# Attention scores by 32 rows of TensorE, context loads behind the 1/deviation row, and self-attention's projection input a step ahead

**Profiler page.** One profiled execution on the slowest core, in us unless ns is written; L12 is line 12 of the kernel. 1 busy time (PEld: TensorE's weight loads), 2 busy tenths in 40 slices (PEclk: granted clock), 3 DMA queues, 4 the chain that ended last, 5 costly groups with the idle time before them and its releaser, 6 DMA issues.

```text
span 352.6 us, 8709 instructions
## 1 busy us (share of the span) xinstructions
PE 314.4 (89%) x2990; PEld 264.8 (75%) x3001; DVE 264.4 (75%) x736; ACT 223.4 (63%) x447; POOL 173.0 (49%) x214
## 2 busy tenths in 40 slices
PE   8899899999999978889898967569998999999991
PEld 4588788888878856667677745128998999999991
DVE  3598877878768886789899875977688788766730
ACT  2467668576587667474544664402598988999770
POOL 2667856427254163334433324641456866685423
PEclk9999999999999999999999998999999999999997
DMA  6925425144162003920000011003628866966122
GB/s 206 366 59 148 64 92 149 7 146 96 53 156 37 22 0 127 337 76 17 31 30 15 31 46 45 1 2 85 216 39 275 233 194 211 302 167 176 17 30 30
DMA packets 28175, 38.22 MB, mean 108 GB/s; under 512 B 5168, under 2 KB 21680, under 8 KB 28144
## 3 DMA queue, kind: packets, MB, share of 16 engines
q1 hardware_dynamic: 25168, 33.88, 31.3%
q0 software_dynamic: 2976, 3.93, 6.1%
HBM read 33.60 MB, written 4.21 MB: 107 GB/s over the span
## 4 chain that ended last, share of the span: by engine, by line
PE 47%; DVE 16%; issue 13%; ACT 11%; DMA 5%; POOL 5%; POOLq 1%; SPq 0%; ACTq 0%; DVEq 0%
ACT hid_h L1542 4%; ACT bank L1543 4%; PE bank L845 3%; PE bank L482 3%; PE bank L493 3%; DMA shared<-rstd_dram 3%; PE bank L846 3%; PE bank L847 3%; PE bank L505 3%; DVE over L1160 3%; PE bank L459 2%; PE bank L830 2%; PE bank L832 2%; PE bank L831 2%; PE bank L418 2%
## 5 line engine op out<-in xcount | busy, mean ns | idle before, releaser
L1751 POOL DMA_INDIRECT out<-y,tok_out x16 | 29.8, 1863 | 34.0 <-ACT y L1513 31.8
L845 PE MATMUL bank<-w_h,hid_h 128*128 128x256 f32 x128 | 37.4, 292 | 2.2 <-DVE hid_l L1237 2.2
L1237 DVE TENSOR_TENSOR hid_l<-bank,hid_h 128x512 fp32r<-128x512 f32 x32 | 22.1, 692 | 21.8 <-ACT bank L1543 21.7
L1542 ACT ACTIVATE hid_h<-bank,b 128x256 fp32r<-128x256 f32 x64 | 33.0, 515 | 6.0 <-PE bank L832 5.7
L1319 ACT ACTIVATE arena<-arena,nmx 128x256 f32<-128x256 f32 x64 | 29.1, 502 | 11.8 <-DVE nmx L954 11.7
L830 PE MATMUL bank<-exT_h,w_h 128*128 128x256 f32 x128 | 36.3, 283 | 0.0
L846 PE MATMUL bank<-w_l,hid_h 128*128 128x256 f32 x128 | 35.7, 279 | 0.0
L847 PE MATMUL bank<-w_h,hid_l 128*128 128x256 f32 x128 | 35.6, 279 | 0.0
L831 PE MATMUL bank<-exT_l,w_h 128*128 128x256 f32 x128 | 35.6, 278 | 0.0
L832 PE MATMUL bank<-exT_h,w_l 128*128 128x256 f32 x128 | 35.6, 278 | 0.0
L1543 ACT ACTIVATE bank<-bank,b 128x256 f32<-128x256 f32 x64 | 31.6, 494 | 0.0
(11 more groups left out here) (252 smaller groups left out, 969.7 us busy)
## 6 DMA issues: line engine op xcount, KB each, us to landing
shared<-in_w SPq DMA_DIRECT2D x16, 1024.0 KB, 9.0
shared<-in_ctxT SPq DMA_DIRECT2D x8, 512.0 KB, 7.1
shared<-in_ctx SPq DMA_DIRECT2D x8, 512.0 KB, 6.2
shared<-rstd_dram SPq DMA_DIRECT2D x7, 256.0 KB, 5.3
b<-in_b SPq DMA_DIRECT2D x8, 128.0 KB, 3.8
out<-x SPq DMA_DIRECT2D x8, 128.0 KB, 1.7
h_dram<-hh SPq DMA_DIRECT2D x8, 128.0 KB, 1.7
arena<-in_x SPq DMA_DIRECT2D x1, 640.0 KB, 8.8
```

Source lines behind the costliest of these rows:

```text
L845: mm(to, hid_h[:, f, cols], w2_h[u][:, f, :], start=(f == 0), stop=False)
L1237: v.tensor_tensor(hid_l[:, fs, :], bank[k][:, :].rearrange("p (f n) -> p f n", f=2), hid_h[:, fs, :].bitcast(FP32), ALU.subtract).then_inc ...
L1542: a.activation(hid_h[:, f, :], features, ACT.Gelu, bias=bias)
L1751: g.indirect_dma_start(out[:, :], bass.IndirectOffsetOnAxis(ap=tok_out[u][q][:, :], axis=0), y[u][q][:, :], None, compute_op=ALU.add).then ...
```

**Starting point.**

| | before |
|---|---|
| time, median of 3 runs (lowest, highest) | 355.62 us (355.0, 355.88) |
| the profiled execution: time, span | 354.45 us, 352.6 us |
| granted TensorE clock, mean over the span | 0.989 |
| TensorE matmul (PE) busy | 314.4 us, 89% |
| TensorE weight load (PEld) busy | 264.8 us, 75% |
| VectorE (DVE) busy | 264.4 us, 75% |
| ScalarE (ACT) busy | 223.4 us, 63% |
| GpSimd (POOL) busy | 173.0 us, 49% |
| chain that ended last, largest shares | PE 47%, DVE 16%, issue 13%, ACT 11%, DMA 5% |

**Reference program.**

```python
def xattn(Q, K, V):                        # Q (16, 64, 256), K = V = ctx (16, 256, 256)
    Qn, Kn = layernorm(Q), layernorm(K)
    q, k, v = Qn @ Wq, Kn @ Wk, V @ Wv     # 8 heads of 32
    A = softmax(clip(einsum('bqhd,bkhd->bhqk', q, k) / 16, -10000, 10000))
    O = layernorm(einsum('bhqk,bkhd->bqhd', A, v))
    return O + gelu(O @ Wo)

def attn(x):                               # 16 heads of 16
    q, k, v = split(x @ W_qkv + b_qkv)
    A = softmax(causal(einsum('bshd,bkhd->bhsk', q, k) / 4))
    return einsum('bhsk,bkhd->bshd', A, v) @ W_out + b_out

x = x + xattn(layernorm(x), ctx, ctx)
x = x + attn(layernorm(x))
x = x + ffn(layernorm(x))                  # each expert takes its top 256 tokens
```

**Patch.**

- Cross-attention scores: the queries are no longer block-diagonal (`qx`); each of the 8 heads has a matmul of its own per sequence, with 32 rows and 64 columns, 16 in one burst. The four row groups write to four banks (`SX`), two of which are those of the transposed probabilities, so the burst waits until these are read (`pT_set`). VectorE's two writes of `bdq` become one of `qx`, with half the elements in all. The second burst in the middle of the step is gone; the first waits for both halves of the keys.
- Self-attention scores: 16 matmuls with 32 rows, 64 columns and 128 moving columns (two heads) in place of 8 with 64 rows and 256 moving columns. The mask is added by 4 matmuls of 256 columns in place of 2 of 512. `bdk` has half the elements. The scores lie in four banks (`SA`).
- The loads of the context of pair m, from pair 3 on, wait until the 1/deviation row of pair m - 2 has landed.
- The order of the self-attention step: TensorE transposes z1 of pair n + 1 ahead of the scores of pair n and projects it right behind them; VectorE makes z1 of pair n + 2 in the step before; `z_ffn` moves between the two halves of the softmax's maximum; `attn_evac_v` goes ahead of `block_keys`; ScalarE evacuates the transposes of h and ao behind the exponentials. The transposes of h go to bank 7, but for the last three pairs.
- Constants, and the loads of the value and output weights and of the value bias, follow the new order of the heads, in more and smaller pieces: 18 transfers count for `sw_in` in place of 12. GpSimd no longer fills `head_scale`.

```diff
@@ -205,6 +206,12 @@
         S = [bank[0], bank[1]]
         R = [bank[2], bank[3]]
         PT = [bank[4], bank[5]]
+        SX = [bank[4], bank[5], bank[0], bank[1]]
+        SA = [wide[2], wide[0]]
         O = bank[6][:, 0:XH * (XD + 1)].rearrange("p (h e) -> p h e", h=XH)
...
@@ -269,6 +276,11 @@
         LG = bank[6][:, 3 * P:4 * P]
         X = bank[7]
+        def h_half(n):
+            return R[1] if isinstance(n, int) and n >= NT - 3 else X[:, D:2 * D]
         passed, half_set, idle_set = sem("passed"), sem("half_set"), sem("idle_set")
         block = ctx.enter_context(nc.Block())
...
@@ -294,7 +306,11 @@
         def _(sp):
             for s in (*x3_out, *h_out):
                 sp.sem_inc(s, 16)
-            def load_pair(m, u):
+            def load_pair(m, u, spread=None):
+                if spread is not None:
+                    sp.wait_ge(rstd_in[u], 16 * spread)
+                    alone(sp)
                 if isinstance(m, int):
                     src_T = t["ctxT"][:, m * 512:(m + 1) * 512]
                     src_N = t["ctx"][m * 512:(m + 1) * 512, :]
...
@@ -336,30 +352,31 @@
             sp.dma_start(x[:, FIRST:PAIRS, :], x_pairs[:, FIRST:PAIRS, :]).then_inc(x_in, 16)
             load_pair(2, 0)
             spread_rstd(1, 1)
-            load_pair(3, 1)
+            load_pair(3, 1, 1)
             spread_rstd(2, 0)
             sp.dma_start(b1[:, :, :], t["b1"]).then_inc(b1_in, 16)
             for i in range(1, 3):
-                load_pair(2 * i + 2, 0)
+                load_pair(2 * i + 2, 0, i)
                 spread_rstd(2 * i + 1, 1)
-                load_pair(2 * i + 3, 1)
+                load_pair(2 * i + 3, 1, i + 1)
                 spread_rstd(2 * i + 2, 0)
...
@@ -472,17 +489,19 @@
                     last = mm(to[:, 0:D], onT[:, c, :], wo[:, c, :], start=(c == 0), stop=(c == DK - 1))
                 last.then_inc(wo_mm, 1)
-            def scores(n, g):
-
-
-                at_least(pe, max_step, 8 * n + 4 * g - 1)
-                for b in range(2):
-                    for r in range(2):
-                        rows = slice(64 * r, 64 * r + 64)
-                        last = mm(S[r][:, b * SK:(b + 1) * SK], bdq[rows, g, b, :], kT[rows, g, b * SK:(b + 1) * SK],
-                                  start=True, stop=True)
-                        if b == 1:
-                            last.then_inc(s_mm, 1)
+            def scores(n):
+                at_least(pe, pT_set, 4 * n)
+                if not isinstance(n, int):
+                    alone(pe)
+                for g in range(2):
+                    for b in range(2):
+                        for i in range(4):
+                            rows = slice(32 * i, 32 * i + 32)
+                            last = mm(SX[i][64 * b:64 * b + 64, g * SK:(g + 1) * SK], qx[rows, g, 64 * b:64 * b + 64],
+                                      kT[rows, g, b * SK:(b + 1) * SK], start=True, stop=True)
+                            if g == 1 and b == 1:
+                                last.then_inc(s_mm, 1)
             def prob_transpose(n, p):
@@ -497,14 +516,14 @@
             def values(n, u):
                 at_least(pe, o_step, 5 * n - 3)
-                for h in range(XH):
-                    if h % 2 == 0:
-                        pe.wait_ge(pT_set, 4 * n + h // 2 + 1)
-                    for k in range(2):
-                        for b in range(2):
-                            last = mm(O[64 * b:64 * b + 64, h, :],
-                                      probT[:, 2 * (h // 2) + b, k, 64 * (h % 2):64 * (h % 2) + 64],
-                                      v1[u][:, 2 * b + k, h, :], start=(k == 0), stop=(k == 1))
+                for i in range(4):
+                    pe.wait_ge(pT_set, 4 * n + i + 1)
+                    for g in range(2):
+                        for k in range(2):
+                            for b in range(2):
+                                last = mm(O[64 * b:64 * b + 64, 4 * g + i, :],
+                                          probT[:, 2 * i + g, k, 64 * b:64 * b + 64],
+                                          v1[u][:, 2 * b + k, 4 * g + i, :], start=(k == 0), stop=(k == 1))
                 last.then_inc(pv_mm, 1)
             def xattn_first():
...
@@ -537,10 +556,9 @@
             def xattn_step(n, u, load, proj, post, ahead, second):
                 w = 1 - u
-                pe.wait_ge(k_set, 2 * n + 1)
+                pe.wait_ge(k_set, 2 * n + 2)
                 pe.wait_ge(q_set, n + 1)
-                scores(n, 0)
-                pe.wait_ge(k_set, 2 * n + 2)
+                scores(n)
                 if isinstance(n, int) and n == 0:
                     keys_values(0, 0, 1)
                 if proj:
...
@@ -593,16 +610,17 @@
                 pe.wait_ge(bdk_set, n + 1)
                 at_least(pe, amax_step, 4 * n)
                 pe.wait_ge(bdk_low_set, n + 1)
-                for r in range(2):
-                    mm(S[r][:, :], rep_id[:, :], causal[:, :, :], start=True, stop=False)
+                at_least(pe, apT_set, 2 * n)
+                for i in range(4):
+                    mm(SA[i // 2][:, i % 2, 0:4 * SQ], rep_id[:, :], causal[:, 0:4, :], start=True, stop=False)
                 for g in range(2):
                     for b in range(2):
-                        for r in range(2):
-                            rows = slice(64 * r, 64 * r + 64)
-                            last = mm(S[r][64 * b:64 * b + 64, 4 * SQ * g:4 * SQ * (g + 1)],
+                        for i in range(4):
+                            rows = slice(32 * i, 32 * i + 32)
+                            last = mm(SA[i // 2][64 * b:64 * b + 64, i % 2, 2 * SQ * g:2 * SQ * (g + 1)],
                                       sqT[rows, g, 64 * b:64 * b + 64], bdk[rows, g, b, :, :], start=False, stop=(g == 1))
-                            if g == 1 and b == 1:
+                            if g == 1 and b == 1 and i % 2 == 1:
                                 last.then_inc(as_mm, 1)
             def z1_transpose(m):
@@ -634,6 +652,9 @@
                     pe.wait_ge(wo_set, NT + 1)
                 else:
                     pe.wait_ge(x3_step, 4 * n - 3)
+                    if not isinstance(n, int) or n < NT - 2:
+                        pe.wait_ge(hT_set, n + 1)
                 for c in range(DK):
                     last = tr(X[:, c * P:(c + 1) * P], ao[:, c * P:(c + 1) * P], ident[:, :])
                 last.then_inc(aoT_mm, 1)
@@ -646,9 +667,9 @@
             def h_transpose(n, u):
                 pe.wait_ge(h_set, n + 1)
-                pe.wait_ge(bdk_set, min(n + 3, NT) if isinstance(n, int) else n + 3)
+                to = h_half(n)
                 for c in range(DK):
-                    last = tr(R[1][:, c * P:(c + 1) * P], hh[u][:, c * P:(c + 1) * P], ident[:, :])
+                    last = tr(to[:, c * P:(c + 1) * P], hh[u][:, c * P:(c + 1) * P], ident[:, :])
                 last.then_inc(hT_mm, 1)
             def gate_logits(n, norms):
...
@@ -699,20 +720,17 @@
                 if not proj:
                     attn_end(n, u)
                     return
+                z1_transpose(n + 1)
                 attn_scores(n)
+                qk_project(n + 1)
                 if second:
                     h_transpose(n - 2, u)
-                if proj:
-                    z1_transpose(n + 1)
+                prob_transpose_attn(n, 0)
+                v_project(n + 1)
                 if post:
                     ao_transpose(n - 1)
-                if proj:
-                    qk_project(n + 1)
                 if second:
                     gate_logits(n - 2, n)
-                prob_transpose_attn(n, 0)
-                if proj:
-                    v_project(n + 1)
                 prob_transpose_attn(n, 1)
                 if post:
                     ao_project(n - 1)
...
@@ -938,18 +956,14 @@
             def evac_q(m):
                 dve.wait_ge(q_mm, m + 1)
-
-                for j in range(2):
-                    last = v.tensor_scalar(bdq[:, :, :, 64 * j:64 * j + 64],
-                                           X[:, 0:D].rearrange("p (g b n) -> p g b n", g=2, b=2),
-                                           head_scale[:, j:j + 1], None, ALU.mult)
-                last.then_inc(q_set, 1)
+                v.tensor_scalar(qx[:, :, :], X[:, 0:D].rearrange("p (g n) -> p g n", g=2), XSCALE, None,
+                                ALU.mult).then_inc(q_set, 1)
             def row_max(n, p):
                 dve.wait_ge(s_mm, 4 * n + p + 1)
                 h = slice(2 * p, 2 * p + 2)
-                link(v.tensor_scalar(prob[:, h, :], S[p % 2][:, :].rearrange("p (j k) -> p j k", j=2),
+                link(v.tensor_scalar(prob[:, h, :], SX[p][:, :].rearrange("p (j k) -> p j k", j=2),
                                      CLIP, -CLIP, ALU.min, ALU.max), max_step, 8 * n + 2 * p + 1)
                 v.reduce_max(nmx[:, h], prob[:, h, :], AX.X, negate=True).then_inc(max_step, 1)
```

(86 more changed lines are left out.)

7 lines of the change are left out of this document (3 added, 4 removed).

**Predicted.** Cross-attention was taken as bound by TensorE; in self-attention VectorE and TensorE were both nearly full. About -7.5 us and -4 us, of which 0.5 us may stay unhidden, summed to -11 us: 344.6 us, range 340.5 to 350.0.

**Effect.** The edit saved 2.4% of the run time.

| | before | after |
|---|---|---|
| time, median | 355.33 us (4 runs, 355.0 to 355.88) | 346.94 us (4 runs, 346.18 to 351.59) |
| ratio | | 0.976, 95% interval 0.9727 to 0.9793 |
| the profiled execution: time, span | 354.45, 352.6 us | 347.18, 345.4 us |
| granted TensorE clock, mean over the span | 0.989 | 0.983 |
| PE / DVE / ACT / POOL busy | 314.4 / 264.4 / 223.4 / 173.0 us | 305.9 / 257.8 / 220.4 / 169.1 us |

The run of 351.59 us is a disturbed one and stands outside the ratio; the other three lie between 346.18 and 347.18 us. The kernel got faster by 2.4%, about 8.4 us, where 11 were forecast.

The account below looks back on a forecast made before the run.

Parts of the forecast that it names:

- The price of the burst: Cross-attention scores: the new burst of 32 passes takes 1.0 to 1.3 us in place of 2.12.
- the strongest case against it: Cross burst 2.2 us without more overlap, self-attention's burst doubled, waits added: about 359 us; chance of slower 0.04.
- a floor of issue: TensorE score passes: short passes cost at least 31 ns each, read from 64 passes in 1.99 us.
- 8 steps: Cross-attention: 0.8 to 1.1 us saved a step, nearly all reaching the end, about -7.5 us.
- The term that was counted as zero: Cross-attention's context loads: should keep the 1/deviation row from becoming the next wait; nothing counted for them.
- Self-attention's -4 us: Self-attention: 0.6 us saved in each of 7 steps, about -4 us, of which 0.5 us may stay unhidden.
- The scores were said to keep 1.09 us: Self-attention scores: twice the passes with half the columns meet the same floor, so about 1.09 us stays.
- The key writes: Self-attention, VectorE: two block-diagonal key writes a step, 477 ns, halved in size, 0.4 us a step off VectorE.
- The wait of TensorE for hh: Self-attention: TensorE idles 0.57 us for hh; 0.2 us a step comes off this wait.

**Why the prediction was right, and where it missed.**

**The forecast held: 346.9 us against 344.6, inside 340.5 to 350.0, on the side named.** The main cause is the one it gave: in cross-attention, which TensorE bounds, the scores of a step need one burst of 32 short passes, 1.05 us, where they needed two of 8 passes and 1.06 us each. But by itself the burst gained only about 2 us (355.33 to 353.34 us); most of the rest in cross-attention needs the gate on the context loads, by which they wait until the 1/deviation row has landed, and which the forecast counted at nothing. The gain is 2.4%: 5.8 us between the first cross-attention scores and the first self-attention scores (117.55 to 111.77 us), 1.9 us in self-attention (67.04 to 65.19), nothing behind it, by one trace of each kernel.

**The price of the burst was right, the reason for it was not.** The estimate was 1.0 to 1.3 us, by 31 to 40 ns a pass; measured were 33 ns, and the strongest case against it, passes that overlap no more than before and a burst of 2.2 us, did not come. But the 31 ns were taken for a floor of issue, and passes of 32 rows with half the moving columns took only 20 ns in self-attention's scores. So 33 ns is not that floor, and that the number fell into its range was in part luck. As an estimate, eight tiles side by side at the 215 ns of a full-array f32 pass would give 27 ns a pass; what makes the rest is not shown. With the long 64-row tiles put back into the one burst, it took 1.93 us and the kernel 350.28 us: the short tiles carry about 3.3 us of the 8.4 (3.75 us by the traces). The Trainium skill, in "TensorE: Matmul & The Clock Gate", section "Part 3: Packing small matmuls — row/col tiling", says that matmuls on different tiles of the array run at the same time and gives 3.07 times for four row tiles and 6.32 times for nine tiles. Here eight tiles of 32 rows and 64 columns gave 215 / 33 = 6.5 times, by the two pass times of the traces, which lies near those figures. That section also says that matmuls start and end in program order. That a busy tile holds up all matmuls behind it does not follow: with the same matmuls issued row group by row group, where I expected 3.4 us for this reason, the burst took 1.09 us.

**The step that failed in cross-attention: "8 steps".** The forecast took nearly 1 us in each of 8 steps, -7.5 us. Measured were -5.8. Steps 1 to 4 gave 1.0 to 1.2 us each. Step 0 gave nothing: its old second burst filled time in which TensorE now waits for exponentials, 0.32 and 0.66 us. Step 7 gave 0.14 us for the same reason, with waits of 0.36, 1.18 and 0.62 us for exponentials:

```profile
122.99 0.66 PE L512 MATMUL banks<-ident,arena 128*128 128x128 f32 x4 [0.36 <-ACT arena L1333]
...
125.04 0.66 PE L512 MATMUL banks<-ident,arena 128*128 128x128 f32 x4 [1.18 <-ACT arena L1333]
126.32 0.66 PE L512 MATMUL banks<-ident,arena 128*128 128x128 f32 x4 [0.62 <-ACT arena L1333]
```

Steps 5 and 6 gave 0.7 us each. In both VectorE waits for the 1/deviation row, but only in step 5 does this reach TensorE, which then waits 1.00 us for VectorE's copy behind the multiplication, where it waited 0.54 us before; in step 6 TensorE has one wait, of 0.26 us, for exponentials:

```profile
97.89 1.29 DVE L936 TENSOR_TENSOR shared<-banks,shared 128x512 f32<-128x512 f32 x2 [1.33 <-DMA shared<-rstd_dram]
...
111.29 0.69 DVE L936 TENSOR_TENSOR shared<-banks,shared 128x512 f32<-128x512 f32 x1 [0.55 <-DMA shared<-rstd_dram]
```

```profile
99.65 1.13 PE L476 MATMUL banks<-zqT,wq 128*128 128x128 f32 x8 [1.00 <-DVE onT L972]
...
108.18 0.66 PE L512 MATMUL banks<-ident,arena 128*128 128x128 f32 x4 [0.26 <-ACT arena L1333]
```

The row that is missing at 97.89 us was issued at 93.28 us, and self-attention's weights right behind it, at 93.65 us; these the change does not hold back. That they are what delays it was not tried.

**The term that was counted as zero: the context loads.** The forecast said that they should keep the row from becoming the next wait, and gave them no price. The direction was right, and the price is about as large as that of the tiles: without the gate the changed kernel took 350.17 us, 3.2 us more (2.7 us by the traces). With the loads issued right behind the row it needs 5.2 us to land (median), behind a gate 3.7 us; VectorE's wait for it is 6.7 us in all against 1.9 us, and TensorE waits 3.67 us against 1.00 us for the copy that VectorE makes behind it. With the cross-attention tiles alone, and neither gate nor changes to self-attention, the kernel took 353.34 us (median of six executions between 350.32 and 355.5 us), a gain of 0.7%, with 8.1 us of VectorE's waits and 5.36 us of TensorE's. The two parts are therefore not independent: the tiles take TensorE to the point where the row is the next limit, and the gate moves that limit. In the kernel before VectorE's wait was 3.3 us in all and TensorE's behind it 0.98 us, and these small numbers were the sign. The gate alone was not run; by these 0.98 us it had about 1 us to give there, as an estimate. The Trainium skill, in "DMA: Bandwidth & Descriptors", section "Issuing engines are not separate DMA queues", says that transfers run on the same 16 DMA engines and interleave with each other, whichever engine started them. Here SyncE starts all of them, and the row's 5.2 us with loads behind it against 3.7 us without fit this.

**Self-attention's -4 us came out at -1.9.** Two sizes were wrong, and one wait was not seen.
- The scores were said to keep 1.09 us, by a floor of 31 ns a pass. They took 0.63 us, 20 ns a pass; the floor was that of passes with 128-row weights, and doesn't hold for 32 rows. This was to the good, but TensorE's time alone isn't what bounds a step.
- The key writes were halved in size and got 131 ns shorter each (477 to 346 ns), 0.26 us a step, where 0.4 us were forecast.
- The wait of TensorE for hh, the normalised input of the experts, of which 0.2 us a step were to go, went altogether (0.57 to 0.97 us), but waits of 0.47 us for ScalarE's copy of its transpose and 0.45 us for the copy of the gate logits came in its place.
- The steady step fell from about 9.6 to 9.4 us, not by 0.6. Its new limit is a loop through both engines: VectorE needs 6.5 us from its first read of the scores to the end of its copy of the gate logits, which stands behind the value and key writes; TensorE's value matmuls wait for that copy; and then 2.9 us pass until VectorE reads the next scores, for which it waits 0.5 us. These are the wait of TensorE and the wait of VectorE in one such step:

```profile
175.94 1.13 PE L695 MATMUL banks<-vbd,probs 128*64 128x34 f32 x32 [0.45 <-DVE gate_row L1124]
```

```profile
178.56 0.69 DVE L1070 TENSOR_REDUCE amx<-banks 128x8 f32<-128x512 f32 x1 [0.53 <-PE banks L621]
```

With the copy moved ahead of the key writes the wait for the copy and VectorE's wait for the scores vanished and the steps took 8.9 us. The time of that kernel, 346.55 us, did not show it beyond its spread.

The new order still is worth something: with the old one and everything else kept the kernel took 349.22 us, 2.3 us more. Its trace shows 0.9 us of that in self-attention, in the last step above all (9.58 and 8.59 us), and another 1.2 us ahead of it, in a stretch at a lower granted clock (0.84 between 120 and 130 us), and their cause is open. So by the traces the order gave about half of self-attention's 1.9 us, and the smaller scores and key writes the other half (67.04 to 66.12 us).

**What to carry to other kernels.**

Matmuls with few rows and columns are worth cutting to tiles that lie side by side, in one burst to several banks, where TensorE bounds the stretch; count the steps in which it does one by one, for at the ends of a loop another engine hides the gain. When the bound engine gets faster, look for the next wait in the row of small waits of before: here the wait for a row of 2 KB, spread to all partitions with 1 MB of loads issued right behind it, stood at 3.3 us, rose to 8.1 us, and took much of the gain until the loads waited for it. For a step that two engines share, follow the loop from each wait to the next; a busy share of 90% on both does not say which of them sets its length.

**What the runs showed of the hardware.**

- In a burst of 32, f32 passes with weights of 32 rows and 64 columns took 33 ns each with 256 moving columns and 20 ns with 128. With 256 moving columns, passes with weights of 64 rows and 128 columns took 133 ns each in bursts of 8 and 120 ns in one of 16, and full-array passes 215 ns.
- The order in which tiles of the array are issued made little difference (1.05 and 1.09 us), though one order puts eight passes for the same 32 rows behind each other.
- TensorE's granted clock fell from the level of 2.4 to that of 1.2 GHz at the end of cross-attention in two of the traces, behind waits of 0.37, 1.17 and 0.62 us for exponentials (the mean granted clock between 131 and 136 us was 0.72 in one of them), and not in others with the same waits, that of the earlier copy among them; the output projection's four passes then took 1.91 in place of 1.03 us. The four other executions of the kernel with the earlier copy were 3 to 4.5 us longer than the profiled one, and had mean granted clocks of 0.979 to 0.983 in place of 0.996.
